# A one-layer language model block: attention heads paired in halves of the array, one dense memory head, and one instruction order per engine

**Profile.** The page is one execution under the profiler, slowest core; times in us unless marked ns, Lnnn a source line. Parts: engine busy times, 40 slices in busy tenths (PEclk is TensorE's granted clock), DMA queues, the critical chain, the costliest instruction groups (busy, mean ns, idle before and its releaser), DMA issues. The chain is left out here.

```text
span 6047.0 us, 75222 instructions
## 1 busy us (share of the span) xinstructions
PE 5256.0 (87%) x24537; PEld 3365.2 (56%) x24537; DVE 2747.1 (45%) x11062; ACT 2262.0 (37%) x6491; POOL 4048.9 (67%) x4209
## 2 busy tenths in 40 slices
PE   4688989987998889999897788899789989899788
PEld 1345445554556564576663454555546656657666
DVE  3555544445445345444453345444454444445321
ACT  0224333442444342444432342444324434444333
POOL 1367747677577776567772774777757777776773
PEclk8689988998899899999998888899889989899889
DMA  6012211122112122112121121111212112121221
GB/s 135 26 49 53 58 38 51 45 53 62 40 51 53 49 53 56 39 48 54 50 53 29 50 53 44 52 49 46 54 46 53 52 53 53 53 53 49 53 53 27
DMA packets 265627, 307.66 MB, mean 51 GB/s; under 512 B 198420, under 2 KB 198548, under 8 KB 265236
## 3 DMA queue, kind: packets, MB, share of 16 engines
q0 software_dynamic: 134144, 270.82, 17.1%
q10 hardware_dynamic: 65568, 16.78, 1.2%
q1 hardware_dynamic: 65524, 15.25, 1.2%
HBM read 301.52 MB, written 17.83 MB: 53 GB/s over the span
## 5 line engine op out<-in xcount | busy, mean ns | idle before, releaser
L591 POOL DMA_INDIRECT G<-kv_table,row_u x4096 | 3954.1, 965 | 1830.1 <-issue 1220.9
L1117 DVE TENSOR_REDUCE mx<-bank 128x1 f32<-128x512 f32 (+3 forms) x1152 | 709.3, 623 | 1894.6 <-PE bank L752 862.1
L685 ACT ACTIVATE G<-G,weight 128x128 f32<-128x128 f32 x4096 | 1248.1, 390 | 514.4 <-DMA G<-kv_table,row_u 513.9
L637 ACT ACTIVATE PT<-bank 128x512 f32<-128x512 f32 x1088 | 645.6, 595 | 2083.9 <-PE bank L788 1017.5
L873 PE MATMUL bank<-G,ident 128*128 128x128 f32 x8192 | 1120.7, 296 | 221.1 <-ACT G L685 221.0
L873 PEld LDWEIGHTS bank<-G,ident 128*128 128x128 f32 x8192 | 1086.8, 210 | 402.4 <-ACT G L685 255.7
L752 PE MATMUL bank<-x1T,q 65*128 65x512 f32 (+3 forms) x1280 | 681.8, 640 | 110.6 <-ACT q L620 96.0
L759 PE MATMUL bank<-k2T,q 128*128 128x512 f32 (+3 forms) x1280 | 577.4, 554 | 64.6 <-issue 43.6
L802 PE MATMUL bank<-PT,x 128*65 128x512 f32 x1088 | 585.1, 624 | 33.0 <-ACT PT L637 33.0
L806 PE MATMUL bank<-PT,v 128*65 128x128 f32 x4352 | 581.9, 279 | 31.8 <-ACT PT L637 31.8
L806 PEld LDWEIGHTS bank<-PT,v 128*65 128x65 f32 x4352 | 510.6, 142 | 169.7 <-issue 87.5
(11 more groups left out here) (185 smaller groups left out, 3658.3 us busy)
## 6 DMA issues: line engine op xcount, KB each, us to landing
G<-kv_table,row_u POOLq DMA_INDIRECT x4096
rule_buf<-in_L_tok_rule_transform SPq DMA_DIRECT2D x160, 80.0 KB, 2.6
kv_table<-in_L_ffn_keys_table ACTq DMA_DIRECT2D x1, 8192.0 KB, 32.5
kv_table<-in_L_ffn_values_table ACTq DMA_DIRECT2D x1, 8192.0 KB, 62.8
out_rows<-obuf SPq DMA_DIRECT2D x32, 32.0 KB
e_a<-in_L_tok_a_n,ids POOLq DMA_INDIRECT x32, 2.5
e_b<-in_L_tok_b_n,ids POOLq DMA_INDIRECT x32, 2.5
rule_i<-in_L_tok_token_rules,ids POOLq DMA_INDIRECT x32, 2.4
```

The source lines that it names most:

```text
L591: pool.indirect_dma_start(G[:, n % SLOTS, r, :], None, kv_table, bass.IndirectOffsetOnAxis(ap=row_u[:, u % RING, c:c + 1], axis=0),).then_ ...
L637: nc.scalar.activation(PT[:, n % NPT, :], src[:, :], ACT.Exp).then_inc(s_xar, 1)
L685: last = nc.scalar.mul(G[:, slot, r, :], G[:, slot, r, :], weight[:, u % RING, h, at:at + 1])
L1117: V.tensor_reduce(dst, src[:, 0:n * P], AX, ALU.max, negate=single).then_inc(s_xdr, 1)
```

**Old kernel.**

| what | before |
|---|---|
| median of 3 runs | 6041.1 us (6036.16 to 6047.84) |
| the profiled execution: time, span | 6048.82 us, 6047.0 us |
| TensorE (PE) busy | 5256.0 us, 87%, 24537 matmul records |
| weight loads (PEld) busy | 3365.2 us, 56% |
| GpSimd (POOL) busy | 4048.9 us, 67%, 4209 instructions |
| VectorE (DVE) busy | 2747.1 us, 45%, 11062 instructions |
| ScalarE (ACT) busy | 2262.0 us, 37%, 6491 instructions |
| mean granted TensorE clock | 0.909 of full speed |
| PE busy on the value products (lines 802, 806) | 585.1 and 581.9 us |
| PE busy on the sums of gathered rows (line 873) | 1120.7 us |
| PE busy on the rule products (line 844) | 399.3 us |
| PE busy on mask and maximum matmuls (lines 788, 762, 791) | 213.4, 120.1 and 50.7 us |
| DMA moved | 307.66 MB, 51 GB/s |

**Reference program.**

```python
# token embedding, EMBED = NFREQ = 64, NRULES = 100
fourier = a_n[token_ids] * jnp.cos(ang) + b_n[token_ids] * jnp.sin(ang)
base = jnp.einsum('bsf,df->bsd', fourier, proj_w) + proj_b
h = jnp.einsum('bsd,bsde->bse', base, rule_transform[token_rules[token_ids]])

# attention 1, on x = layernorm(h), 8 heads of 64
kq = jnp.einsum('nbjd,nbkd->nbjk', keys, queries)      # causal mask, softmax over k
ctx = jnp.einsum('nbsj,nbjd->nbsd', softmax(kq), x @ value_in)
h = h + jnp.einsum('nbsd,nde->bse', ctx, value_out)

# memory, on x = layernorm(h): 2 x 64 sub-keys a head, 4096 rows a head
scores, idx = top_k(sim(2 halves), 16)
final_scores, pk_idx = top_k(scores[0][:, None] + scores[1][None, :], 16)
w = softmax(final_scores)
k = jnp.einsum('bnhk,bnhkd->bnhd', w, keys_table[ind])
v = jnp.einsum('bnhk,bnhkd->bnhd', w, values_table[ind])

# attention 2: queries x @ Wq / 8 against k, causal softmax, sum of v, times Wo
h = h + out @ Wo
```

**Change tried.**

- Attention: the 8 heads go as 4 pairs. Head 2p works in rows 0 to 63 of the array, head 2p+1 in rows 64 to 127 for the scores, and in columns 0 to 63 and 64 to 127 for the products with the values. Scores are computed once. VectorE adds the mask, moves them to SBUF and takes the extreme in one instruction; ScalarE takes the exponential in SBUF and sums it; TensorE transposes the probabilities (fp32), ScalarE copies them out of PSUM, and TensorE multiplies them with the values.
- One head of eight (`ND = 1`) is dense: for each of 32 chunks of 128 memory rows TensorE forms the score and rank sums of all 128 tokens, ScalarE takes the exponential, VectorE cuts it by rank, and TensorE multiplies it with the chunk of the table, which SyncE loads. Seven heads are gathered.
- The embedding's rule product has two matmuls of 256 columns in two column halves of the array in place of one of 512.
- PSUM: one pool of 3 banks (`X`) serves nearly all steps, 2 banks serve scores, 1 each the value products, the dense sums and the rule sums.
- Order: a list of steps with durations, needs, buffers taken and given is put in order by a greedy loop when the program is built; each engine then has an order of its own and waits for exactly the steps it needs.

```diff
-    ND = 0
+    ND = 1
-    NPT = 2
-    NXA = 3
+    NPT = 3
+    NX = 3
+    NE = 3
+    NSS = 16
+    LATER = 1.3
@@ the steps and their order
+                    step(("PE", "s", *g, c), 0.03 + 0.267 * n, place, needs, takes, ...)
+                    step(("DVE", "s", *g, c), 0.16 + 0.304 * n, place, [("PE", "s", *g, c)], [], [("xs", *g, c)])
+                step(("ACT", "e", *g), 0.4 + 0.213 * n_blocks, place + 0.01, [("DVE", "s", *g, chunks(u) - 1)])
+                    step(("PE", "tr", *g, j), 0.03 + 0.22 * n, place + 0.02, needs, takes, ...)
+                    step(("ACT", "tr", *g, j), 0.09 + 0.21 * n, place + 0.02, [("PE", "tr", *g, j)], [], [("tr", *g, j)])
+                    step(("PE", "pv", *g, j), 0.03 + 0.214 * n, place + 0.03, needs, [], [("pt", *g, j)])
...
+                step(("POOL", "g", u, h, half), 10.1, n, needs, [("G", ("g", n))], [], 0.1)
...
+    order, slot, given = arrange()
@@ scores and their maximum
-                            last = nc.tensor.matmul(dstD[:, 0:n * P], q1[:, r, i * P:(i + 1) * P], x1T[:, at:at + n * P],
-                                                    start=True, stop=not diagonal)
-                            last = nc.tensor.matmul(dstD[:, (n - 1) * P:n * P], ident_bf[:], mask[:], start=False, stop=True)
-                        V.tensor_reduce(dst, src[:, 0:n * P], AX, ALU.max, negate=single).then_inc(s_xdr, 1)
+                        for e in range(2):
+                            rows = slice(e * D, (e + 1) * D)
+                            q, keys = (q1[rows, p, :], x1T[rows, at:at + n]) if att == 1 else (q2[rows, p, :], k2T[rows, p, at:at + n])
+                            last = nc.tensor.matmul(XS[e][:, 0:n], q, keys, start=True, stop=True)
+                            V.tensor_tensor_reduce(SS[:, at:at + n * P], XS[e][:, 0:n * P], add, -1.0,
+                                                   least[:, k, e, c - 1:c] if c else -LOWEST, ALU.add, ALU.min,
+                                                   least[:, k, e, c:c + 1]).then_inc(s_max, 1)
@@ probabilities, transposed
-                            last = nc.tensor.matmul(dst[:, :], x1T[:, at:at + P], q1[:, r, :], start=True, stop=not diagonal)
-                        nc.scalar.activation(PT[:, n % NPT, :], src[:, :], ACT.Exp).then_inc(s_xar, 1)
+                            nc.scalar.activation(p, p, ACT.Exp, bias=least[:, at, e, chunks(g[1]) - 1:chunks(g[1])], scale=-1.0,
+                                                 accum_out=sums[:, at, e:e + 1]).then_inc(s_exp, 1)
+                                last = nc.tensor.transpose(dst[:, (2 * i + e) * P:(2 * i + e + 1) * P], SS[:, at:at + P], ident[:])
+                        nc.scalar.copy(PT[:, slot["pt", *g, j], 0:width], X[slot["tr", *g, j]][:, 0:width]).then_inc(s_xa, 1)
@@ values
-                            last = nc.tensor.matmul(Z[0:D1, :], x1[:, xtile(first_tile(u) + j), :], PT[:, n % NPT, :], ...)
+                            for e in range(2):
+                                v = x1[:, xtile(first_tile(u) + t), :] if att == 1 else v2[:, t, 2 * p + e, :]
+                                last = nc.tensor.matmul(Z[e * D:(e + 1) * D, 0:P], v, PT[:, at, (2 * i + e) * P:(2 * i + e + 1) * P],
+                                                        start=t == 0, stop=t == blocks(u) - 1)
@@ rule products
-                        nc.tensor.matmul(ACC[0:D, :], rule_buf[:, n % 2, c % RULE_CHUNKS, :], masked[:, no[item] % NM, :],
-                                         start=c == 0, stop=c == RC - 1).then_inc(s_ruled, 1)
+                        for e in range(2):
+                            last = nc.tensor.matmul(RACC[e * D:(e + 1) * D, 0:BANK // 2], rule_buf[:, piece % 2, c % RULE_CHUNKS, :],
+                                                    masked[:, n % NM, e * BANK // 2:(e + 1) * BANK // 2], start=c == 0, stop=c == RC - 1)
@@ dense head, TensorE and VectorE
+                        for part in range(1, 4):
+                            nc.tensor.matmul(dst[:, 0:W], sel[:, c, :], dT[:, part, :], start=part == 1, stop=part == 3)
+                        nc.tensor.matmul(dst[:, W:2 * W], sel[:, c, :], dT[:, 0, :], start=True, stop=True).then_inc(s_x, 1)
...
+                            last = nc.tensor.matmul(ACC[:, cols], E[:, n % NE, cols], tab[:, n % TAB_SLOTS, d, :],
+                                                    start=c == 0 and d == 0, stop=c == CHUNKS - 1, skip_group_check=True)
...
+                        V.scalar_tensor_tensor(e, X[slot["db", u, c]][:, W:2 * W], 0.0, e, ALU.max, ALU.min).then_inc(s_xv, 1)
```

More of the change, by code:

```diff
@@ L97, in lm_block @@
     chunks = lambda u: (blocks(u) + BLK - 1) // BLK
[L98 to L163, removed]
@@ L197, in lm_block @@
-    for g in range(GROUPS):
[L198 to L227, removed]
@@ L242, in lm_block @@
[L242 to L247, removed]
+    halves = lambda u: (blocks(u) + 1) // 2
+    LAST = PAIRS - 1
+    room = dict(X=NX, XS=1, SS=NSS, PT=NPT, Z=1, ZT=2, LEAST=4, G=SLOTS, Q1=1, Q2=1, X2=1, X2T=RX, H0=2, H1=RH, XG=XGROUPS,
+                PKS=1, RING=RING, E=NE, TAB=TAB_SLOTS, DT=1, ACC=1, RACC=1, ROW=1, M=NM, EMB=2, RULES=2)
@@ new lines, in arrange, with fits, begin @@
+    def arrange():
+        order = {e: [] for e in ("PE", "ACT", "DVE", "POOL", "SP")}
+        left = {name: len(s[2]) for name, s in steps.items()}
+        then = {name: [] for name in steps}
+        number = {name: n for n, name in enumerate(steps)}
+        for name, s in steps.items():
+            for other in s[2]:
+                then[other].append(name)
+        free = {pool: list(range(n)) for pool, n in room.items()}
+        held, slot, given, giver = {}, {}, {}, {}
+        able = {e: [] for e in order}
+        idle = set(order)
+        events = []
+        now = 0.0
+        def fits(pool, size):
+            if size == 1:
+                return free[pool][:1]
+            at = next((a for a in sorted(free[pool]) if all(a + k in free[pool] for k in range(size))), None)
+            return [] if at is None else list(range(at, at + size))
+        def begin(engine):
+            full = set()
+            for entry in sorted(able[engine]):
+                name = entry[2]
+                length, _, _, takes, _, _ = steps[name]
+                found = []
+                for pool, key, *size in takes:
+                    parts = fits(pool, size[0] if size else 1) if pool not in full else []
+                    if not parts:
+                        if pool == "SS":
+                            full.add(pool)
+                        break
+                    found.append((pool, key, parts))
+                else:
+                    for pool, key, parts in found:
+                        for part in parts:
+                            free[pool].remove(part)
+                        held[key] = (pool, parts)
+                        slot[key] = parts[0]
+                        given[key] = giver.get((pool, parts[0]))
+                    able[engine].remove(entry)
+                    order[engine].append(name)
+                    idle.discard(engine)
+                    events.append((now + length, number[name], name, False))
+                    return True
+            return False
+        for name, n in left.items():
+            if not n:
+                able[name[0]].append((steps[name][1], number[name], name))
+        while any(len(able[e]) for e in order) or events:
+            while any([begin(e) for e in order if e in idle and able[e]]):
+                pass
+            event = min(events)
+            events.remove(event)
+            now, _, name, landed = event
+            if not landed:
+                idle.add(name[0])
+                events.append((now + steps[name][5], number[name], name, True))
+                continue
+            for key in steps[name][4]:
+                pool, parts = held.pop(key)
+                for part in parts:
+                    free[pool].append(part)
+                    giver[pool, part] = name
+            for other in then[name]:
+                left[other] -= 1
+                if not left[other]:
+                    able[other[0]].append((steps[other][1], number[other], other))
+        assert sum(len(o) for o in order.values()) == len(steps)
+        return order, slot, given
@@ L312, in lm_block @@
         pks = sb("pks", [P, NP, NKEYS])
-        work = sb("work", [P, NP * NKEYS])
         sv = sb("sv", [P, NP, TOPK])
@@ L459, in _ @@
                 act.wait_ge(s_wP, 1)
-                nc.scalar.copy(M1[0:D, :, 0:D], bank[0][0:D, :].rearrange("p (n e) -> p n e", e=D))
-                nc.scalar.copy(WX1[0:D, :, 0:D], bank[1][0:D, :].rearrange("p (n e) -> p n e", e=D))
+                nc.scalar.copy(MQ[by_x1, :], bank[0][0:D, :])
+                for r in range(2):
+                    rows = slice(r * D, (r + 1) * D)
```

(142 more changed lines are left out.)

996 lines of the change are left out of this document (484 added, 512 removed).

**Estimate beforehand.** The prediction took GpSimd's gathers as the limit: 217 us until the first gather, 4528 of gathers, 90 of embedding gathers, waits of 125 and 102, and a tail of 81 gave 5143 us, put at 5130, range 4970 to 5400.

**Outcome.** New time over old: 0.8498, so faster.

The kernel after takes 5137.6 us (median of 4 runs, 5133.2 to 5142.5), the kernel before 6044.5 us (median of 4, 6036.2 to 6059.4). The ratio is 0.8498, with a 95% interval of 0.8478 to 0.8517: 907 us less.

What follows compares the result with a forecast made beforehand.

Steps and rivals of the forecast that it cites:

- Two limits before the change: Kernel before: TensorE, busy 5256 of 6047 us, and GpSimd, 5175 us with issue gaps, both stand near their limit.
- GpSimd becomes the limit: Kernel after: with TensorE at about 3800 us at most, GpSimd's 3584 gathers, 4528 us, set the time.
- The sum of 5143 us: Whole span along GpSimd: 217 us until the first gather, gathers 4528, embedding gathers 90, waits 125 and 102, tail 81.
- the predicted 5130 us: Kernel after: forecast time, the 5143 us sum with cheaper transposes and shorter tail roughly paying for leftover stalls.
- the wait that was counted twice: GpSimd's start-up: a wait for rows of 125 us, added besides the 217 us until the first gather.
- the long wait that did not come: GpSimd, where the second batch begins: one long wait of 102 us.
- TensorE comes to about 3800 us at most: TensorE's busy time after: savings in sums, scores, values, rule, mask and maximum matmuls, plus 500 us of dense head.
- terms of the wrong size: TensorE's account: scores and value products 1210 us less, rule products 200 less, dense head 500 more, transposes no cheaper.
- predicted 3250 us: VectorE's busy time: rises from 2747 to some 3250 us, which should fit, tightly where rows are long.
- The other side: TensorE: halves don't overlap, about 5200 us busy, fixed orders add stalls, time near 6150 us; chance of slower 0.04.
- The risk: Instruction order: orders fixed in advance from wrong durations add stalls, part of the way to a time near 6150 us.

**Why the prediction was right in its time and wrong in its reason.**

The main cause of the 907 us is that TensorE's work fell from 5256 to 4192 us busy, above all because the two heads of a pair overlap in two halves of the array. With both heads put into the same half and all else kept, the kernel took 6148.8 us, 1011 us more than with pairing, and TensorE's busy time rose by 1113 us. The dense head was needed beside it: without it (4096 gathers) the kernel took 5611.3 us, with GpSimd occupied for 97% of the stretch of its gathers. On the kernel before, the dense head alone made things 98 us slower, because it makes TensorE busy for 297 us more, and it was already busy for 87% of the span. So the change without the dense head gives -449 us, the dense head without the rest +98 us, both together -907 us.

Point by point:

- Two limits before the change: right. With 512 gathers left out of the kernel before, it became 294 us faster, less than the 647 us that GpSimd saved; both engines held it.
- "GpSimd becomes the limit": this step failed. With half of the gathers left out of the kernel after, it took 5123.4 us, 14 less. The estimate for GpSimd alone, from the run without the dense head, is 4960 us. What holds the kernel after is TensorE's in-order sequence with its waits for VectorE and ScalarE, 4192 + 948 us.
- The sum of 5143 us walks along GpSimd: 217 us until the first gather, 4528 of gathers with their gaps, 90 of embedding gathers, 125 waiting for rows, 102 for the longest wait for a sum, 81 after the last gather. One term stands in it twice: in the kernel before, the long wait for rows (124.0 us) ends with the first gather, so the 217 us hold it already.

```profile
217.24 0.95 POOL L591 DMA_INDIRECT G<-kv_table,row_u  x1 [123.96 <-DVE row_u L1078]
```

In the kernel after, the same walk has 211.5 us until the first gather, 4548 of gathers, 60 of embedding gathers (48 come after the first gather, not 72), 63 after the last one, and 258 us of waits, 256 of them for TensorE and none longer than 31.5 us: 5140 us, the whole span. The sum had no term for many small waits. That the predicted 5130 us lies 8 us from the 5137.6 measured is luck: the wait that was counted twice and the long wait that did not come (125 + 102 us) stood in for them.

- "TensorE comes to about 3800 us at most" (3822 when the terms are added up): wrong by 370 us. Three quarters of it, 278 us, are terms of the wrong size, each read from its group's own time. Scores and value products fell by 568 + 416 = 984 us and not by 1210, as the overlap of two halves is not complete; the rule products by 138 and not by 200; the dense head, put at 500, has 1079. On the other side the transposes, priced like the 1202 us of the transposed scores, took 766, and small matmuls that have no term fell by 163. The last 92 us come from the method: all groups together fell by 1156 us, the engine's busy time by 1064. Before, the groups add up to 6085 us where the engine has 5256, because records of different lines overlap, so that a group that goes doesn't take all of its time off the engine. The mask and maximum matmuls are the clearest case: 384 us by their groups, but for only 68 of them no other record was open.
- What the prediction left out of the account: an engine that needs 3800 or 4200 us of work doesn't finish in that time when its operands come from two others. Before the change TensorE already stood for 791 us; adding that to its work gives 4983 us. It stands for 157 us more after the change: 239 us of new waits for banks of scores that VectorE empties, while the wait for scaled rows fell from 221 to 112.
- VectorE: predicted 3250 us, measured 3094. It is not the limit by its own work, but half of TensorE's waits end with it.
- The other side, halves that do not overlap, was priced at 5200 us of TensorE and 6150 us of time. With both heads in one half TensorE had 5304 us and the kernel took 6148.8 us, with the dense head and the new order in it.
- The order from a list of steps: named in the prediction only as a risk. With all durations of TensorE, ScalarE and VectorE set to one number the same work took 6683.2 us. The risk was real, and the durations in the kernel were good enough to avoid it. How much the new order wins over the old kind was not isolated. A hint: the kernel after with both heads in one half was only 9 us faster than the kernel before with a dense head (6148.8 against 6158.2 us), so without pairing, the scores computed once and the new order brought hardly anything there.

On the overlap, the Trainium skill, "TensorEngine Tiling (Array Packing)", section "Overview", gives "Up to 2×" where the small dimension is at most 64, and its section "Tiling Modes" says that different tiles can execute loads and matmuls in parallel. The traces agree in kind: 1286 to 691 us is 1.86x for the scores (two row halves), 1238 to 751 us is 1.65x for the values (two column halves), both from the kernel with the two heads in one half to the kernel after.

**What to carry to other kernels.**

When two engines are both near their limit, a change that moves work from one to the other can lose: the dense head, which takes an eighth of the gathers off GpSimd and puts matmuls on TensorE, cost 98 us on the kernel before. The same change pays (-474 us) once the second engine has been relieved: price both engines' busy time plus the idle time that they already have, not only the one that is fuller. Don't subtract the busy times of groups from that of the engine where groups overlap, and don't count a wait again that lies inside a stretch already counted. Occupancy is no proof of a limit: GpSimd was occupied for 93% of the stretch of its gathers, and taking half of them away won 14 us. Taking work away is the test. Where a static order is made from durations, keep them measured: wrong ones cost 1546 us here, more than the whole gain of 907.

**What the runs showed of the hardware that was not expected.**

- TensorE's granted clock is for the most part lower where the engine has less to do, which works against savings: 0.931 with the engine 90% busy (the dense head alone on the kernel before), 0.927 with the engine 89% busy (the kernel before with 3584 gathers), 0.893 at 82% (after), 0.818 at 70% (after, without the dense head), 0.812 at 69% (after, wrong durations). It is not the busy share alone: with both heads in one half the clock is 0.875 at 86%, below the kernel after. These are means over the span of two levels, 1.2 and 2.4 GHz. With the same work, the wrongly ordered kernel has TensorE busy for 4618 us where the other has 4192, and a record of the sums takes 324 ns in the mean where the other has 305. Within the kernel after, the clock is 0.98 from 1000 to 1500 us, where TensorE is busy for 452 of 500 us, and 0.80 from 4000 to 4500 us, where it is busy for 373. The Trainium skill, "TensorE: Matmul & The Clock Gate", part 1, says that the default state is throttled and activity releases the throttle; these two stretches agree.

```profile
1000.00:1500.00 500.00, 452.10 (x3765) 317.13 (x3762) 347.77 (x1481) 322.18 (x872) 368.61 (x376) 0.98 0.26 69
...
4000.00:4500.00 500.00, 373.34 (x2595) 288.52 (x2595) 243.08 (x1127) 245.92 (x749) 380.83 (x392) 0.80 0.25 67
```

- What a group costs its engine depends on what runs beside it. The dense head's matmuls keep TensorE busy for 793 us on the kernel before and for 828 on the kernel after (each moment counted once), but no other matmul record is open for only 257 us in the one and for 557 in the other. The engine's busy time rose by 297 and 272 us, the second beside one head's sums less and a clock of 0.893 in place of 0.818.
- An fp32 transpose of 128 x 128 is one record and cost 765.6/4352 = 0.18 us of busy time; an fp32 matmul of 128 columns that sums gathered rows is two records and cost 991.4/3584 = 0.28 us. All transposes together have 766 us, the second computing of the scores that they replace had 1202.
